# The order of the partitions in the q and k stacks of a decoder layer

**Trace summary.** One profiled execution on the slowest core, in us unless ns is written; L12 is line 12 of the kernel. 1 busy time (PEld: TensorE's weight loads), 2 busy tenths in 40 slices (PEclk: granted clock), 3 DMA queues, 4 the chain that ended last, 5 costly groups with the idle time before them and its releaser, 6 DMA issues.

```text
span 1083.2 us, 27275 instructions
## 1 busy us (share of the span) xinstructions
PE 993.2 (92%) x8728; PEld 828.8 (77%) x8728; DVE 833.2 (77%) x3347; ACT 718.0 (66%) x2624; POOL 364.3 (34%) x408
## 2 busy tenths in 40 slices
PE   2578999999999999999999999999999999999883
PEld 2367688887878788887978888797878878787752
DVE  2845777979788787978788787978878787889583
ACT  3647667676766777676776867676677767676360
POOL 2140424333342333433242433334233333222322
PEclk9789999999999999999999999999999999999996
DMA  8533332505152341505133250514234150511010
GB/s 281 104 75 54 84 87 60 120 16 127 41 118 63 80 101 42 112 29 130 51 86 95 60 121 13 129 41 110 71 80 101 38 112 23 130 31 42 21 43 19
DMA packets 66477, 85.03 MB, mean 79 GB/s; under 512 B 21024, under 2 KB 51872, under 8 KB 63264
## 3 DMA queue, kind: packets, MB, share of 16 engines
q1 hardware_dynamic: 65904, 83.29, 32.1%
q10 hardware_dynamic: 432, 0.01, 0.0%
HBM read 65.17 MB, written 18.09 MB: 77 GB/s over the span
## 4 chain that ended last, share of the span: by engine, by line
PE 73%; DVE 9%; DMA 5%; issue 5%; POOL 3%; ACT 2%; SPq 2%; DVEq 0%; POOLq 0%
PE proj_bank L997 20%; PE probsT_bank L1124 13%; PE out_bank L1156 12%; PE score_bank L1113 8%; PE proj_bank L1005 8%; PE proj_bank L1087 6%; DVE masked L862 3%; PE score_bank L1106 3%; PE proj_bank L1012 3%; DMA k_st<-parts_dram 2%; DVE probsT L901 2%; POOL y2T_l L553 2%; SPq L471 1%; DVE recip L895 1%; DMA recip_dram<-recip_t 1%
## 5 line engine op out<-in xcount | busy, mean ns | idle before, releaser
L709 ACT ACTIVATE probs<-masked,neg_max 128x128 f32<-128x128 f32 (+1 forms) x1024 | 456.4, 448 | 242.3 <-DVE neg_max L862 238.8
L901 DVE COPY probsT<-probsT_bank 128x384 f32<-128x384 f32 x512 | 260.0, 549 | 59.6 <-PE probsT_bank L1124 59.3
L1124 PE MATMUL probsT_bank<-ident,probs 128*128 128x128 f32 x1536 | 217.5, 277 | 5.5 <-ACT probs L709 3.9
L1124 PEld LDWEIGHTS probsT_bank<-ident,probs 128*128 128x128 f32 x1536 | 172.0, 141 | 31.0 <-issue 15.4
L709 ACT ACTIVATION_READ_ACCUMULATOR probs<-masked,neg_max 128x1 f32 x1024 | 194.5, 190 | 0.0
L862 DVE CUSTOM_DVE_ANT_0 masked<-score_bank,mask 128x128 f32<-128x128 f32 (+1 forms) x512 | 152.3, 353 | 48.4 <-PE score_bank L1106 44.9
L862 DVE CUSTOM_DVE_ANT_0 masked<-score_bank,rel_mask 128x128 f32<-128x128 f32 (+1 forms) x512 | 152.3, 352 | 45.8 <-PE score_bank L1113 42.5
L1156 PE MATMUL out_bank<-probsT,v 128*32 128x256 f32 (+3 forms) x2048 | 146.9, 334 | 17.9 <-DVE probsT L901 17.9
L1156 PEld LDWEIGHTS out_bank<-probsT,v 128*32 128x32 f32 (+1 forms) x2048 | 92.5, 124 | 75.7 <-DVE probsT L901 26.1
L1113 PE MATMUL score_bank<-k,q 64*128 64x128 f32 (+1 forms) x1024 | 118.5, 350 | 2.1 <-DVE neg_max L862 2.0
L551 POOL CAST y2T_h<-recip 128x512 fp32r<-128x512 f32 x64 | 39.9, 623 | 197.0 <-DVE recip L895 197.0
(11 more groups left out here) (119 smaller groups left out, 2137.1 us busy)
## 6 DMA issues: line engine op xcount, KB each, us to landing
recip<-recip_dram SPq DMA_DIRECT2D x128, 128.0 KB, 2.9
parts_dram<-parts SPq DMA_DIRECT2D x32, 384.0 KB, 3.2
q_st<-parts_dram SPq DMA_DIRECT2D x96, 128.0 KB, 4.3
k_st<-parts_dram SPq DMA_DIRECT2D x96, 128.0 KB, 4.5
xT_raw<-in_xT SPq DMA_DIRECT2D x16, 256.0 KB, 3.5
x_in<-in_x SPq DMA_DIRECT2D x16, 256.0 KB, 3.5
cT_raw<-in_cT SPq DMA_DIRECT2D x16, 256.0 KB, 4.0
recip<-recip_dram SPq DMA_DIRECT2D x128, 32.0 KB, 1.9
```

The source lines that it names most:

```text
L709: done = nc.scalar.activation(probs[:, t % HEAD_SLOTS, lo:hi], masked[:, t % 2, lo:hi], ACT.Exp, bias=neg_max[:, t % 2, q:q + 1], scale=-1 ...
L901: nc.vector.tensor_copy(probsT[:, copy_slot(t)], probsT_bank[t % 2][:, 0:SC]).then_inc(turned_copied, 1)
L1124: done = nc.tensor.transpose(probsT_bank[t % 2][:, c * P:(c + 1) * P], probs[:, t % HEAD_SLOTS, c * P:(c + 1) * P], ident[:])
```

**Timings so far.**

| | before |
|---|---|
| time, median of three | 1088.62 us |
| the profiled execution, its own time | 1084.99 us |
| span in its profile | 1083.2 us |
| granted TensorE clock, mean share of full speed | 0.982 |
| TensorE matmuls busy | 993.2 us (92%) |
| VectorE busy | 833.2 us (77%) |
| ScalarE busy | 718.0 us (66%) |
| GpSimd busy | 364.3 us (34%) |
| packets of the sync queue (q1), share of 16 DMA engines | 32.1% |
| q_st loads: count, size, median to landing | 96, 128 KB, 4.3 us |
| k_st loads: count, size, median to landing | 96, 128 KB, 4.5 us |

**Task.**

```
qkv = x @ W_attn + b_attn
q, k, v = split(qkv, 3)              # each [16, 256, 256]
q, k = rope(q), rope(k)              # 16 heads x 16 dimensions
att = einsum('bhqd,bhkd->bhqk', q, k) / 4
att = softmax(where(causal, att, -inf))
y = einsum('bhqk,bhkd->bhqd', att, v)
x = layernorm(x + y @ W_proj + b_proj)
```

**Change tried.** A stack load with slot s wrote the 16 neighbouring partitions 16s to 16s+15. It now writes partitions s, s+6, s+12, ..., s+90. The 16 source rows, their sizes, the number of loads and the waits stay as they are, and q_st and k_st are reordered alike.

```
 for s in range(SLOTS):            # SLOTS = 6, D1 = 16
     sp.dma_start(
-        st[s * D1:(s + 1) * D1].rearrange("d h t -> d (h t)"),
+        st[s:SLOTS * D1:SLOTS].rearrange("d h t -> d (h t)"),
         parts_dram[n, order[s]].rearrange("(d h) c t -> d (h c t)", d=D1),
     ).then_inc(stacks_loaded, 16)
```

**Outcome.** The edit hardly moved the run time (-0.39%).

Ten runs each: the changed kernel took 1084.82 us (median, 1082.49 to 1088.63), the kernel before 1089.73 us (1087.23 to 1090.90). The ratio is 0.9961 with a 95% interval of 0.9945 to 0.9976, a gain of 4.2 us (2.6 to 6.0), worked out as 0.0039 x 1089.73. It is the ratio of the means, 1085.13 and 1089.41 us; the medians lie 4.9 us apart.

The account below looks back on a forecast made before the run. The prediction took TensorE to bound the kernel over nearly all of its span, with stack loads beneath its work. Its terms, 2.0 + 0.3 + 0.9 = 3.2 us, took 1088.6 to 1085.4 us, range 1083.3 to 1088.8.

Parts of the forecast that it names:

- The rate of the loads: Stack loads to 16 neighbouring partitions move 139 GB/s with full DMA engines; spread rows would land at up to twice that.
- The first wait: TensorE stands 9.73 us for a stack, VectorE only 2.02 us before the first masking; 2.0 us come back.
- The second wait: TensorE's 1.12 us wait for a stack, with VectorE still making the low half of x1T; 0.3 us counted.
- The third wait: TensorE's third wait for a stack, 0.93 us, would be given back whole.
- The thirteen later sequences: Their stacks are already loaded and TensorE is full, so earlier stacks gain nothing; shorter reciprocal transfers may give some tenths.
- The chances: Chances given for the whole change: faster by over 0.3% 0.40, within 0.3% 0.55, slower by over 0.3% 0.05.
- The other side: Scattered rows cost the write side more, loads land later, all three waits grow: about 1092 us; slower chance 0.05.

**Why the prediction was right, and where its terms were off.**

**The main cause.** Loads that write every sixth partition land sooner, in 2.7 to 2.8 us and not 4.3 to 4.5, and this takes away three waits of TensorE for the stacks of sequences 0, 1 and 2. With only these three sequences spread, the kernel took 1086.04 us against 1088.50 (ratio 0.9974, 0.9963 to 0.9985), 2.8 us less; with only the other thirteen spread the ratio was 0.9995 (0.9982 to 1.0007), no measurable gain.

The profiles size the waits behind the first one. TensorE turns x1 once in each body (`proj_bank<-ident,x`), shortly ahead of the next sequence's first scores, so the stretch from one turning to the next holds one wait for a stack. The stretches start at 86.66, 138.58 and 201.62 us in the kernel before and at 88.03, 139.91 and 201.86 in the kernel after; the last ends at 1003.02 and 1002.98. In the table "stood" is TensorE's idle time with a stack load as its releaser; all figures are us and from one execution of each kernel.

| rows of a load | sequence 1: stretch, stood | sequence 2: stretch, stood | the thirteen later: stretch, stood |
|---|---|---|---|
| neighbours everywhere (before) | 51.92, 1.12 | 63.04, 0.93 | 801.40, 0 |
| spread in the setup alone | 51.93, 0 | 62.68, 0.53 | 802.22, 0.69 |
| spread for the thirteen later | 51.90, 0 | 66.22, 2.59 | 801.27, 0 |
| spread for the first three | 51.94, 0 | 61.98, 0 | 801.34, 0 |
| spread everywhere (the change) | 51.88, 0 | 61.95, 0 | 801.12, 0 |
| every second partition everywhere | 51.92, 0 | 61.99, 0 | 801.21, 0 |

**The rate of the loads.** The forecast was that 16 neighbouring partitions slow a load whose DMA engines are full, and that spread rows land at up to twice the rate. In the stretch of 313 to 316 us the rate went from 139 GB/s at an engine share of 1.02 to 228 at 0.73. Right, with a factor of 1.6, which is also that of the landings (4.3 to 4.5 us against 2.7 to 2.8). The rate of one window depends on what falls into it: two other executions with neighbouring rows show 164 GB/s there, at shares of 1.06 and 1.15.

The Trainium skill, "SBUF — State Buffer", section "Door 1: The DMA port swizzle", says that neighbouring partitions share a port by fours, so that partitions 0 to 15 reach 4 of 16 ports, for about 109 GB/s. Counted on its table, a load of every sixth partition reaches 13 or 14 ports, with at most two rows on any, and one of every second partition 8 ports. The traces agree in direction. In the window of 78 to 80 us, before and after,

```profile
78.00:80.00 2.00, 2.00 (x17) 1.96 (x17) 1.58 (x2) 1.02 (x3) 1.65 (x2) 1.00 1.09 131
```

```profile
78.00:80.00 2.00, 2.00 (x19) 2.00 (x18) 0.81 (x5) 1.07 (x3) 1.17 (x3) 1.00 0.70 197
```

the stack loads move 131 GB/s before and 197 after. The 131 is above the page's figure for one load, and here loads to different partitions were under way together: six of q_st went out from 74.0 to 76.2 us and took 2.9 to 6.0 us to land. The kernel with every second partition shows 205 GB/s in this window. No run here placed spread rows on few ports, so that it is ports, and not neighbours as such, is not shown by the runs alone.

**The first wait, forecast at 2.0 us.** It was taken from VectorE's gap of 2.02 us ahead of the first masking, and not from TensorE's 9.73 us. That was the right gap, but all of it was counted; this is the term that the forecast had too large. TensorE itself waits for the last instruction of VectorE's setup, and from the end of that to the first masking 0.73 us remain with the stacks long there. The gap was 0.73 or 0.74 us in all four profiled kernels with spread rows in the setup, and 2.01 and 1.90 us in the two with neighbours. So the term is 2.01 - 0.73 = 1.3 us; with the setup body alone spread 1.5 us (0.5 to 2.5) were measured. A wait that names a DMA as its last releaser hides the releaser just behind it.

**The second wait, forecast at 0.3 us.** It was worth nothing, and it isn't even there in every execution. The forecast took it from VectorE, which is still making the low half of x1T when the scores come. The rows of the kernel before, and then after:

```profile
86.66 0.60 PE L989 MATMUL proj_bank<-ident,x 128*128 128x128 f32 x4
...
87.97 0.69 DVE L811 TENSOR_TENSOR x1T_l<-proj_bank,x1T_h 128x512 fp32r<-128x512 f32 x1 [7.84 <-ACT x1T_h L682]
...
88.81 0.36 PE L997 MATMUL proj_bank<-x1T_h,wq_h 128*128 128x256 f32 x1
88.85 0.29 DVE L862 CUSTOM_DVE_ANT_0 masked<-score_bank,mask 128x128 f32<-128x128 f32 x1 [0.19 <-PE score_bank L1106]
```

```profile
88.03 0.60 PE L989 MATMUL proj_bank<-ident,x 128*128 128x128 f32 x4
88.46 0.49 PE L1106 MATMUL score_bank<-k_st,q_st 96*128 96x128 bf16 x4
...
89.33 0.69 DVE L811 TENSOR_TENSOR x1T_l<-proj_bank,x1T_h 128x512 fp32r<-128x512 f32 x1 [7.84 <-ACT x1T_h L682]
89.94 0.28 DVE L862 CUSTOM_DVE_ANT_0 masked<-score_bank,mask 128x128 f32<-128x128 f32 x1
...
90.17 0.36 PE L997 MATMUL proj_bank<-x1T_h,wq_h 128*128 128x256 f32 x1 [1.21 <-DVE x1T_l L811]
```

From the turning of x1 to the first masking it was 88.85 - 86.66 = 2.19 us and is 89.94 - 88.03 = 1.91, 0.3 us less. But TensorE, which bounds the kernel here, goes on with the projection of x1T (wq_h), and that waits for VectorE's x1T_l: 88.81 - 86.66 = 2.15 us before, 90.17 - 88.03 = 2.14 after, in both 0.15 us behind the end of x1T_l. The stretches of the table, 51.88 to 51.94 us with the wait and without, say the same.

**The third wait, forecast at 0.9 us.** Here TensorE itself is held up. In the executions before and after, the time from the turning ahead of it (probsT_bank, 141.42 and 142.75 us) to the scores (143.22 and 143.46 us) went from 1.80 to 0.71 us, so 1.1 us. But the wait differs from execution to execution. The stretch took 61.95 to 61.99 us in the three kernels that spread these rows, and 62.68, 63.04 and 66.22 in the three that did not: 0.7, 1.1 and 4.3 us. In the longest case TensorE stood 2.59 us, and the twelve projection matmuls behind it started 0.21 us apart at a granted clock of 0.50, where they start 0.12 us apart at 1.00. What made that wait longer is open in part: the k_st loads went out 2.5 us ahead of the turning of x1 (139.21 and 141.69 us), in the kernel before 3.4 us ahead (135.14 and 138.58 us), and took up to 6.2 us to land and not 5.5.

**The thirteen later sequences, forecast at nothing.** With only them spread the gain was 0.5 us (-0.8 to 2.0), so nothing was to be seen in the time. The profiles narrow it down: all thirteen together took 801.40 us before and 801.12 after, with the granted clock at 1.00, so 0.3 us. That their stacks are always early is not quite so: one of the three executions in which they had neighbouring rows shows a wait of 0.69 us at one of them, and its stretch took 802.22 us. Right in the main.

**The sum.** Forecast 3.2 us; the terms as the executions before and after size them give 1.3 + 0 + 1.1 + 0.3 = 2.7, the three sequences measured 2.8 and the full change 4.2 (2.6 to 6.0). The predicted time of 1085.4 us is 0.6 above the measured median of 1084.82. The chances put "within 0.3%" ahead, and the measured ratio, 0.9961, is a little beyond; the forecast ratio lay close to that bound. That the sum came so near is in part luck: the first two terms were 0.7 and 0.3 us too large, and the third too small for any execution with a long third wait. It was also taken from 1088.62 us, the median of three runs, where ten give 1089.73.

The 1.4 us between 2.8 and 4.2 are at least in part scatter: the mean of the full change, 1085.13 us, lies only 0.6 us below the mean with three sequences spread, 1085.73 (measured beside other runs of the kernel before), and the two partial kernels multiply to 0.9974 x 0.9995 = 0.9969, inside the full change's interval. The rest, beyond the 0.3 us of the thirteen later sequences, stays open.

**The other side, rows that write slower when scattered.** It didn't come: the engines' share fell. Only the issue of a load grew, from 0.42 to 0.59 us.

**What to carry to other kernels.**

Where a window shows the DMA engines full at half the rate that they reach elsewhere in the same kernel, look at which partitions one load writes: a stride of two did as well here as a stride of six, at no other cost seen than 0.17 us of issue, and both sides of a contraction can be reordered alike without further work. Price the faster load by the waits that end on these loads, and each of those by the interval to the next releaser: 9.7 us of wait were worth 1.3, and 1.12 us were worth nothing, because the bounding engine's next work waited for another engine. A wait in one profile is also one sample: the third was 0.5, 0.9 and 2.6 us in three executions, so look at several before putting a price on it.

**What the runs showed of the hardware.**

- The issue of a load on the sync queue took 0.42 us (median) for 16 neighbouring partitions and 0.59 us for the same 16 rows at a stride of two or six.
- The clock moves single executions by more than this change does: the ten runs after went from 1082.49 us at a mean granted clock of 0.985 to 1088.63 us at 0.978. In the profiled executions before and after, windows with a clock of 0.50 lie only in the first 78 us and behind 1060 us, and TensorE had idle stretches ahead of each. A wait for a stack may bring such a window about, though one case does not show it: behind the wait of 2.59 us, in the kernel with the thirteen later sequences spread, the granted clock was 0.50 from 148 to 150 us, and behind waits of 0.93 and 0.53 us at the same place it stayed at 1.00.
